# The first stage of a fused attention and expert kernel, rebuilt around transposed rows

### Which function is being tuned?

```python
xn = _layernorm(x, axis=-1)                       # x: 4096 x 256
x = x + attn(xn) + experts(xn)
# attn: q, k, v = xn@Wq+bq, xn@Wk+bk, xn@Wv+bv in 8 heads of 32; each query sees keys within 64 rows;
#       y = layernorm(xn + softmax(q k / sqrt(32)) v @ Wo + bo) * gamma + beta
#       y + gelu(y@W1+b1) @ W2 + b2               # 1024 wide
# experts: scores = softmax(xn@gate_w.T + gate_b); the best 2 of 8, weights renormalised
#       sum of w * (silu((xn@gw.T+gb) * (xn@uw.T+ub)) @ dw.T + db)   # 816 wide
```

### What was edited?

Normalisation moves from VectorE to ScalarE, which writes the kept rows directly; VectorE only prepares scale and shift. The transposed rows of four groups are kept, and go to DRAM transposed. The gate, padded to 32 columns, becomes the stationary operand over four column tiles of TensorE, and its logits are turned back afterwards. Windows come back transposed, so TensorE's window transposes go; GpSimd splits each window instead of ScalarE and VectorE. Of the keys and values of a window, the first 128 rows are copied from the window before. Routing steps move to later slots of the opening turn, and the zero filling of the record buffer moves behind the stores of the rows.

```diff
...
+                store_xt(g)
+            sp.wait_ge(pads_filled, 32)
+            for g in range(2):
+                sp.wait_ge(xt_stored[g], 16)
+            load_group(0)
+            for g in range(XB, NG):
+                store_xt(g)
+            sp.wait_ge(xt_stored[2], 16)
+            sp.wait_ge(xw_split, 1)
+            load_group(1)
+            for n in range(FILLS):
+                fill(n)
...
+            def split_window(g, cs):
+                pool.wait_ge(win_loaded, g * 16 + 16)
+                settle(pool)
+                nc.gpsimd.tensor_copy(xw_h[:, :, cs], xwin[:, :, cs]).then_inc(xw_hi, 1)
+                pool.wait_ge(xw_hi, g + 1)
+                nc.gpsimd.tensor_tensor(xw_l[:, :, cs], xwin[:, :, cs], xw_h[:, :, cs].bitcast(F32), ALU.subtract).then_inc(xw_split, 1)
...
+                else:
+                    split_window(0, slice(0, WN))
...
+            split_window(1, slice(WIN, WN))
+            wait_first_done(pool)
+            pool.wait_ge(bo_ready, 1)
+            add_bias(0)
...
+            with pool.Fori(0, NG - 2) as g:
                 scatter(g)
                 residual(g)
                 settle(pool)
                 add_bias(g + 1)
+
+                pool.wait_ge(m_hi, g * 2 + 1)
+                settle(pool)
+                split_window(g + 2, slice(WIN, WN))
+                settle(pool)
+            scatter(NG - 2)
+            residual(NG - 2)
+            add_bias(NG - 1)
...
+            def normalise_group(g):
+                act.wait_ge(shift_ready, g + 1)
+                for t in range(GT):
+                    nc.scalar.activation(xn[:, g * GT + t, :], xg[:, g % XB, t, :], ACT.Identity, bias=shift[:, g % 2, t:t + 1],
+                                         scale=rstd[:, g % 2, t:t + 1]).then_inc(xn_ready, 1)
+
+            def copy_group(g):
                 act.wait_ge(xt_full, g + 1)
-                act.wait_ge(gate_full, g + 1)
+                if g >= GH:
+                    act.wait_ge(gate_full, 1)
+                    act.wait_ge(xt_stored[g % GH], 16)
                 for k in range(KC):
-                    nc.scalar.activation(xt[:, par % 2, k, :], bank[2 * (par % 2) + k][:, :], ACT.Copy).then_inc(xt_copied, 1)
-            act.sem_inc(xt_copied, 4)
+                    nc.scalar.activation(xt[:, g % GH, k, :], bank[2 * (g % 2) + k][:, :], ACT.Copy).then_inc(xt_copied, 1)
...
+            def v_front(at):
+                b, n = m_use("V1", at)
+                act.wait_ge(m_full[b], n + 1)
+                nc.scalar.activation(v[:, 0, :, :], v[:, GT, :, :], ACT.Copy).then_inc(v_kept, 1)
...
+                nc.vector.scalar_tensor_tensor(shift[:, g % 2], mv[:, g % 2, :, 0], -1.0, rstd[:, g % 2], ALU.mult, ALU.mult).then_inc(shift_ready, 1)
...
+            def k_front(at):
+
+                full("K0", at)
+                nc.vector.tensor_copy(k[:, :, 0:P], k[:, :, GN:WN]).then_inc(k_kept, 1)
+                dve.wait_ge(k_kept, at.g + 1)
+
+            def k_copy(at, c):
+                bk, free = full(f"K{c}", at)
+                nc.vector.tensor_scalar(k[:, c, P:WN], bk[:, :], col[:, 2 + c:3 + c], None, ALU.add).then_inc(free, 1)
...
                     if j == 0 and at.seg == "first":
                         wait_first_done(dve)
-                        route_starts(at)
-                        add_bv(at)
+                        route_second()
+                    elif j == 1 and at.seg == "first":
+                        keep_counts(at)
                     elif j == 0:
                         dense_sum(at, 0)
                         dense_sum(at, 1)
                     elif j == 1 and at.seg != "first":
                         dense_sum(at, 2)
...
                     if at.seg == "first":
                         if j == 1:
+                            route_starts()
+                        elif j == 2:
                             route_weights()
-                        elif j == 2:
+                        elif j == 3:
                             route_blocks()
...
+            def gate_groups(h):
+
+                pe.wait_ge(xt_copied, (h + 1) * GH * KC)
+                for k in range(KC):
+                    for n in range(GH):
+                        ins = nc.tensor.matmul(bank[4 + h][n * LW:(n + 1) * LW, :], gate_s[:, k, :], xt[:, n, k, :], start=(k == 0), stop=(k == KC - 1))
+                ins.then_inc(gate_full, 1)
+
+            def turn_logits(h):
+                pe.wait_ge(lt_copied, h + 1)
                 for t in range(GT):
-                    for k in range(KC):
-                        ins = nc.tensor.matmul(bank[4][:, ds(g * (GT * E) + t * E, E)], xt[:, par % 2, k, t * P:(t + 1) * P], gate_s[:, k, :],
-                                               start=(k == 0), stop=(k == KC - 1))
-                ins.then_inc(gate_full, 1)
-            with pe.Fori(0, NG // XB) as i:
-                turn_group(i * XB, 0)
-                for par in range(XB):
-                    if par + 1 < XB:
-                        turn_group(i * XB + (par + 1), par + 1)
-                    gate_group(i * XB + par, par)
+                    ins = nc.tensor.transpose(bank[4 + h][:, t * P:(t + 1) * P], lt[:, h, t * P:(t + 1) * P], ident)
+                ins.then_inc(logits_full, 1)
...
+            for g in range(GH + 1):
+                turn_group(g)
+            pe.wait_ge(small_loaded, 16 * SMALL)
+            gate_groups(0)
+            for g in range(GH + 1, NG):
+                turn_group(g)
+            turn_logits(0)
+            gate_groups(1)
...
+            def keys(at, c):
+                bk, full = take(f"K{c}", at)
+                for k in range(KC):
+                    ins = passes(bk[:, :], parts(wk_s, k, slice(c * P, (c + 1) * P)), pair(xw_h, xw_l, every, k, slice(P, WN)), k == 0, k == KC - 1)
...
-            pe.wait_ge(win_loaded, 16)
-            for n in range(3):
-                window(LEADING, n)
+            pe.wait_ge(xw_split, 1)
             query(LEADING, 0)
             query(LEADING, 1)
+            turn_logits(1)
...
                 begin_slot(0)
-                if at.seg == "first":
-                    counts(at)
-                    project_bv(at)
                 fill(0, *range(FC1))
                 half_slot(0)
                 fill(1, *range(FC1))
                 times_v(at, 0)
-                if more:
-                    pe.wait_ge(win_loaded, g * 16 + 32)
-                    window(at, 0)
-                    window(at, 1)
                 scores(at, 2)
                 begin_slot(1)
+                if at.seg == "first":
+                    counts(at)
                 fill(2, 0, 1, 2, 3)
                 half_slot(1)
                 fill(2, 4, 5, 6, 7)
                 times_v(at, 1)
-                if more:
-                    window(at, 2)
                 scores(at, 3)
                 begin_slot(2)
                 if more:
+                    pe.wait_ge(xw_split, g + 2)
                     query(at, 0)
                 half_slot(2)
                 if more:
                     query(at, 1)
                     keys(at, 0)
-                    keys(at, 1)
                 times_v(at, 2)
                 if more:
-                    keys(at, 2)
-                    keys(at, 3)
-                    values(at, 0)
+                    keys(at, 1)
                     values(at, 1)
-                    for n in (2, 3):
-                        b, use = m_use(f"K{n}", at)
-                        pe.wait_ge(m_free[b], use + 1)
+                    b, use = m_use("K1", at)
+                    pe.wait_ge(m_free[b], use + 1)
                     scores(at, GT)
                 begin_slot(3)
...
```

More of the change, by code:

```diff
@@ L28 @@
 PADROWS = S + 2 * WIN
+GH = NG // 2
+LW = 32
 BT = 2 * P
@@ L78 @@
 V = [f"V{j}" for j in range(WT)]
-LEAD = ["XT0", "XT1", "XT2", "Q0", "Q1", "K0", "K1", "K2", "K3"] + V
-TURN = (["Y0", "Y1", "O0", "XT0", "XT1", "A0", "Y2", "O1", "XT2", "A1", "Q0", "Q1", "K0", "K1", "O2", "K2", "K3", "V0", "V1",
+LEAD = ["Q0", "Q1", "K0", "K1", "K2", "K3"] + V + ["BO"]
+TURN = (["Y0", "Y1", "O0", "A0", "Y2", "O1", "A1", "Q0", "Q1", "K0", "O2", "K1", "V1",
          "A2", "V2", "O3", "V3", "A3", "V4", "Y3", "X0", "X1"] + [f"F{c}" for c in range(FC1)])
-FIRST = ["C", "BO"] + [u for u in TURN if u[0] != "Y"]
+FIRST = ["O0", "A0", "C0", "C1"] + [u for u in TURN if u[0] != "Y" and u not in ("O0", "A0")]
 LAST = [u for u in TURN if u not in LEAD]
@@ L127, in tile_at @@
     return 0 if turn.seg == "lead" else turn.g * GT + j
-ROUTE_EXP, ROUTE_PICKS = 14, 15
+ROUTE_EXP, ROUTE_PICKS = 15, 16
 ROUTE_SLOTS = 23
@@ L190, in program @@
         first, tile = phase()
-        gate_s = tile("gate_s", [KC, E])
+        gate_s = tile("gate_s", [KC, LW])
         wraw = tile("wraw", [2, KC * F1])
         xg = tile("xg", [XB, GT, D])
-        xt = tile("xt", [2, KC, GN])
+        xt = tile("xt", [GH, KC, GN])
+        lt = tile("lt", [2, GN])
         st6 = tile("st6", [2, GT, 6])
```

(155 more changed lines are left out.)

54 lines of the change are left out of this document (18 added, 36 removed).

### Where does the old version spend its time?

One profiled execution on the slowest core, in us unless ns is written; L12 is line 12 of the kernel. 1 busy time (PEld: TensorE's weight loads), 2 busy tenths in 40 slices (PEclk: granted clock), 3 DMA queues, 4 the chain that ended last, 5 costly groups with the idle time before them and its releaser, 6 DMA issues.

```text
span 1244.6 us, 30090 instructions
## 1 busy us (share of the span) xinstructions
PE 1097.3 (88%) x9070; PEld 1014.4 (81%) x9070; DVE 877.2 (70%) x2000; ACT 840.9 (68%) x1987; POOL 683.2 (55%) x942
## 2 busy tenths in 40 slices
PE   3978899999999999989799999999999999999950
PEld 3966687878787878777799999999999999999950
DVE  7566565656565656565788888888888888888825
ACT  2455766767675767575587787777777777777730
POOL 6003563535251616163377777777877777777740
PEclk8588999999999999999999999999999999999985
DMA  8880001010101010221431111125411241125129
GB/s 291 272 241 22 35 31 44 34 38 34 38 32 40 30 42 30 74 82 44 154 113 34 34 34 34 35 95 194 142 35 34 88 148 28 34 88 202 44 65 342
DMA packets 68339, 106.73 MB, mean 86 GB/s; under 512 B 7693, under 2 KB 60046, under 8 KB 66640
## 3 DMA queue, kind: packets, MB, share of 16 engines
q1 hardware_dynamic: 60704, 86.55, 21.5%
q0 software_dynamic: 7600, 19.74, 4.5%
HBM read 138.52 MB, written 37.50 MB: 141 GB/s over the span
## 4 chain that ended last, share of the span: by engine, by line
PE 31%; ACT 25%; DVE 23%; issue 15%; DMA 2%; SPq 1%; DVEq 1%; ACTq 0%; POOL 0%; POOLq 0%
PE bank L1221 7%; ACT hf L808 6%; PE bank L1223 6%; PE bank L1222 6%; DVE gu_s L1140 5%; DVE gu_s L1147 5%; ACT gs L801 3%; DVE hf L1160 3%; PE bank L1308 3%; ACT sm L705 2%; PE bank L1346 2%; ACT gu_s L819 2%; DVE ys L1176 2%; PE bank L1339 2%; ACT dw_s L826 2%
## 5 line engine op out<-in xcount | busy, mean ns | idle before, releaser
L1221 PE MATMUL bank<-xt_h,gu_s 128*128 128x256 f32 (+1 forms) x1014 | 291.9, 288 | 24.6 <-DVE hf L1160 22.1
L1222 PE MATMUL bank<-xt_l,gu_s 128*128 128x256 f32 (+1 forms) x1014 | 286.1, 282 | 0.0
L1223 PE MATMUL bank<-xt_h,gu_s 128*128 128x256 f32 (+1 forms) x1014 | 285.6, 282 | 0.0
L630 POOL TENSOR_TENSOR ht<-hf,ht 128x256 fp32r<-128x256 f32 (+1 forms) x273 | 243.2, 903 | 63.0 <-ACT ht L812 53.0
L1147 DVE TENSOR_TENSOR gu_s<-raw_gu,gu_s 128x512 fp32r<-128x512 f32 (+1 forms) x273 | 204.5, 771 | 64.0 <-ACT gu_s L819 63.9
L1221 PEld LDWEIGHTS bank<-xt_h,gu_s 128*128 128x128 f32 (+1 forms) x1014 | 190.7, 188 | 31.9 <-issue 27.8
L1223 PEld LDWEIGHTS bank<-xt_h,gu_s 128*128 128x128 f32 (+1 forms) x1014 | 190.9, 188 | 0.0
L1222 PEld LDWEIGHTS bank<-xt_l,gu_s 128*128 128x128 f32 (+1 forms) x1014 | 190.5, 188 | 0.0
L808 ACT ACTIVATE hf<-hf 128x256 f32<-128x256 f32 (+1 forms) x273 | 113.5, 416 | 88.1 <-DVE hf L1160 83.6
L705 ACT ACTIVATE sm<-sm,least 128x256 f32<-128x256 f32 x256 | 127.3, 501 | 33.2 <-DVE least L992 33.0
L621 POOL TENSOR_TENSOR dw_s<-raw_dw,dw_s 128x256 fp32r<-128x256 f32 x117 | 109.5, 963 | 67.5 <-ACT dw_s L826 66.9
(11 more groups left out here) (177 smaller groups left out, 2811.1 us busy)
## 6 DMA issues: line engine op xcount, KB each, us to landing
raw_gu<-in_gu_dram SPq DMA_DIRECT2D x39, 1648.0 KB
raw_dw<-in_dw_dram SPq DMA_DIRECT2D x39, 768.0 KB
xs_dram<-zrec SPq DMA_DIRECT2D x6, 1677.0 KB, 14.9
xr<-xs_dram SPq DMA_DIRECT2D x39, 258.0 KB, 2.8
yg<-y_dram SPq DMA_DIRECT2D x16, 512.0 KB, 8.3
xwin<-xn_dram SPq DMA_DIRECT2D x8, 640.0 KB, 4.8
raw_dw<-in_dw_dram SPq DMA_DIRECT2D x78, 64.0 KB
xg<-in_x_dram SPq DMA_DIRECT2D x8, 512.0 KB, 6.2
```

The lines of the kernel that those rows point to most:

```text
L630: nc.gpsimd.tensor_tensor(low, hf[0:m, ring(c), :], ht[0:m, p, 0, c, :].bitcast(F32), ALU.subtract).then_inc(h_split, 1)
L1221: nc.tensor.matmul(dst, lhs[0], rhs[0], start=start, stop=False)
L1222: nc.tensor.matmul(dst, lhs[0], rhs[1], start=False, stop=False)
L1223: return nc.tensor.matmul(dst, lhs[1], rhs[0], start=False, stop=stop)
```

### How fast was the old version?

| | |
|---|---|
| time, median of three | 1248.91 us (1248.17 to 1250.75) |
| profiled execution's own time, its span | 1246.48 us, 1244.6 us |
| busy share of the span | TensorE 88%, VectorE 70%, ScalarE 68%, GpSimd 55% |
| 0 to 67.7 us, first stage | TensorE 42.22 us, VectorE 41.30, ScalarE 22.75, GpSimd 23.46; granted clock 0.68, DMA share 0.90 |
| 67.7 to 154 us, lead and opening turn | TensorE 69.17, VectorE 54.21, ScalarE 51.22, GpSimd 28.23; clock 0.90, DMA 0.28 |
| 154 to 588 us, the other turns | TensorE 400.53, VectorE 264.62, ScalarE 298.11, GpSimd 181.33; clock 0.98, DMA 0.12 |
| 280 to 340 us, a stretch of these turns | TensorE 55.53, VectorE 36.00, ScalarE 40.12, GpSimd 21.10; clock 0.97, DMA 0.11 |
| 588 to 1210 us, mostly experts | TensorE 585.40, VectorE 497.45, ScalarE 468.86, GpSimd 450.18; clock 1.00, DMA 0.24 |

### What was predicted before the run?

The prediction took input transfers, then ScalarE, to pace the first stage and TensorE to hold each turn. It summed 1249 - 20 (first stage) - 17 (turns) + 6 (late scatter) to about 1218 us, range 1202 to 1235.

### What happened to the run time?

Change in run time: -2.9%.

The changed kernel takes 1212.95 us, median of four runs (1209.94 to 1215.27), against 1249.83 us for the kernel before beside it on the same chip: ratio 0.9706, 95% interval 0.969 to 0.9722. Its profiled execution took 1211.91 us with a span of 1210.0 us, 34.6 us less than the span before.

What follows compares the result with a forecast made beforehand.

Steps and rivals of the forecast that it cites:

- First stage: Before the first query: gate, normalisation, zero filling and window changes bring it from 67.74 to 48 us, minus 20 us.
- The forecast of what would pace the stage: First stage after the change: input transfers set the pace, then ScalarE at about 3 us a group.
- the 48 us: End of the first stage: the time at which the first query was forecast to start, instead of 67.74 us.
- The prediction's count of 256 narrow ones: Gate of the first stage: 16 wide matmuls were said to replace 256 narrow ones.
- Middle turns: TensorE holds a turn; fewer transposes, key matmuls and value blocks save 2.5 us in each of seven turns, minus 17 us.
- GpSimd's split: Window split added to GpSimd in the turns: some 4 us a turn, fitting its long wait for the residual.
- Late scatter: Opening turn: block table one slot later, about 10 us later relative to the turn, delays GpSimd's scatter; 6 us charged once.
- The prediction's slow case, 1256 us: GpSimd's split stretches VectorE 4 us in seven turns, late scatter holds two turns 10 us each, first stage gains little; slower 0.04.

### Why was the prediction right, and where its sizes were off?

The kernel became 37 us faster (1249.83 to 1212.95 us), where 31 us were forecast. Two things carry it: the first query of attention starts 19.6 us earlier (48.12 instead of 67.74 us), and each of the five middle turns, measured from the square root of one dense layer norm to that of the next, is 3.4 us shorter because TensorE has that much less to do (busy 277.54 instead of 294.68 us in five turns, idle 22.96 against 22.64).

**First stage, forecast 20 us, measured 19.6.** The prediction named the narrow gate on TensorE (rows as weights, eight gate columns streamed), the normalisation that VectorE does beside GpSimd's weight split, the zero filling of the record buffer, and windows that had to be transposed. With the narrow gate alone put back the first query came at 54.30 us, with the normalisation alone back on VectorE at 54.08, with both at 56.70. So each is real, they partly overlap, and together they are 8.6 of the 19.6 us. The other 11.0 us were not tried alone, but the kernel with both put back shows where they lie. It has 4.3 us less than the kernel before between the start of the last gate and the first query, where the kernel before transposes and splits its first window; with the change that window lands transposed and is split while the last groups are still being normalised. It starts the last group's transposes 6.8 us earlier (48.25 instead of 55.03 us). That part fits input that arrived sooner, because a buffer of input is now free once its rows are normalised: the last input transfer was issued at 41.34 us before and 24.92 us after, and the statistics of the last group began at 46.45 and 32.46 us. That this is its only cause is argued, not shown. The zero filling is not seen to matter here: before, it was first issued at 41.82 us, behind the last input transfer, which landed 5.1 us after its issue.

The forecast of what would pace the stage was right in the main: VectorE waits for input up to the last group, and ScalarE needs 0.30 + 2.07 + 1.06 = 3.43 us a group, where about 3 were forecast. It left out one wait: ScalarE stood idle for 2.35 us until 36.08 us, when the wide gate of the first four groups (32.32 to 35.96 us) had released its rows, and normalised the last two groups only behind it. (By the code the copy of the fifth group waits for that gate; with normalisation back on VectorE the trace names the gate as the end of this wait, then 2.95 us.) And the 48 us were set down without a sum, so that they were met to 0.1 us is luck: three more kernels with this same first stage reached the first query at 48.18, 48.68 and 49.87 us.

VectorE's four normalisations take 1.38 us alone and 7.00 us beside GpSimd's work on the last weight, and 10.76 us beside the window's split and the last weight together, in the kernel with both parts put back; ScalarE's four took 2.06 to 2.08 us in each of the eight groups, whatever GpSimd did. By the Trainium skill, "SBUF — State Buffer", section "SBUF: two separate sides", VectorE and GpSimd share a pair of ports under an exclusive lock: of a GpSimd operation and a VectorE operation of a kind that uses the pair, the one that starts first holds it for its whole instruction, the other blocks, and ScalarE never waits. The traces agree: within the 7.00 us one normalisation took 4.66 us, beside a GpSimd subtraction of 4.50 us that began with it.

The gate went from 26.1 us of TensorE for 128 recorded matmuls to 5.9 us for 32. (The prediction's count of 256 narrow ones was wrong: the program issues 64, which the trace records as 128, and 16 wide ones, recorded as 32; its price came from the rows and not from the count.) By the Trainium skill, "TensorEngine Tiling (Array Packing)", section "When to Use Tiling", a product whose streamed side is at most 64 wide should be swapped and spread over column tiles. This gate, eight wide, bears that out for swap and tiles together; neither was tried alone.

**Middle turns, forecast 2.5 us each, measured 3.4.** The mechanism was right: TensorE sets the turn. The term was mis-sized: the prediction took busy sums of 1.7, 3 and 2 us for the ten window transposes, the keys and one value block, saw that they overlap, and cut them to 2.5 without a working. Stretches of the timeline, which do not overlap, come nearer, with some excess: the ten transposes took 1.36 + 0.44 us, the keys about 4.4 us against 3.0, a value block 0.7 to 0.8, together 3.9. With the keys alone computed in full again, a turn grew by 1.33 us and TensorE's busy time by 1.42; the transposes and the value block were not tried alone. Another explanation, that ScalarE and VectorE were relieved of the window's split, was refuted: with the split put back on them a turn grew by 0.15 us, and the whole kernel took 1212.64 us. That GpSimd's split, put at some 4 us a turn, fits into its wait was right too: it took 3.8 us a turn (1.14 + 2.67), GpSimd still waited for the residual's input in each of the five turns, and no wait of TensorE's names the split.

**Late scatter, a charge of 6 us, held.** The table that maps blocks of records to experts was made one slot later in the opening turn, and GpSimd scattered 10.3 us later relative to that turn's square root, where about 10 were forecast. VectorE then waited 5.9 us for the residual and TensorE 3.7 us behind it: the second turn is 69.48 us long where a middle one is 60.1. With the table alone moved back, the second turn took 61.30 us and the kernel 1207.3 us, 5.7 us less by the ratios (0.966 against 0.9706).

**What the prediction left out.** From the first query to the opening turn's square root 6.8 us went, where only one turn's 2.5 us had been counted. With the table back in its slot 2.2 us of them return; the turn's lighter TensorE accounts for about 3.4 by the measure of the middle turns, and the rest is not settled. Experts and tail, unchanged in work, were 3.6 us longer in the one profile: 3.1 us of it lie after the last transpose of the experts (76.9 against 73.8 us), and the profiles of six more kernels, with the same code there, show 73.3 to 76.1 us, so it is taken as the scatter of that stretch and not as an effect of the change.

The prediction's slow case, 1256 us, does not follow from its own terms: 4 us in each of seven turns and 10 us in each of two are 48 us, which with the 17 us taken off for TensorE makes 1280 us with no gain in the first stage and 1260 us with all of it. Of its parts, GpSimd's split did stretch one VectorE operation, off the path, and the late scatter held one turn, not two.

### What carries over to other kernels?

Compare busy and idle time of the engine that you think sets a loop, before and after, between two like events. If the idle time stays (here 22.6 us for five turns before and 23.0 after, 22.5 with the keys in full, 23.8 with the split back on VectorE and ScalarE), the loop got shorter by that engine's work, and a saving is better read from non-overlapping stretches of its timeline than from summed durations. Where VectorE's work falls beside a long GpSimd operation, look at its single durations, and try it on another engine. Try the narrow side of a product as its weight. When a step is moved later because its own engine has room, follow what waits behind it: here one table, a slot late, cost 5.7 us through three engines.

### What did the runs show that was not expected?

The granted clock in the records did not tell TensorE's pace in the first stage. In the kernel with the narrow gate put back it reads 1.00 (2.4 GHz) up to 66 us, yet eight transposes take 1.95 us, and the first products of 512 columns start every 0.43 us (0.23 us in the changed kernel); in the kernel before, with a granted clock of 0.50 (1.2 GHz) between 48 and 56 us, the eight transposes take the same 1.95 us. The durations of like matmuls were the safer reading there.

GpSimd's split in the turns also slows VectorE, at no cost: the copy that widens the softmax shares had a mean of 304 ns and a longest of 483 before, 517 and 1006 after, and a longest of 475 again when GpSimd did not split. No wait of TensorE's names this copy, and the turn did not show it.
